# Even tiles transposed among their own pair's lookups, the next pair's first lookups inside the odd gram, and a new order of the first pair

### What does this kernel compute?

```python
e = jnp.stack([tbl_0[ids[:, 0]], ..., tbl_25[ids[:, 25]]], axis=1)      # 2048 x 26 x 128
combined = jnp.concatenate([dense[:, None, :], e], axis=1)              # 2048 x 27 x 128
interactions = jnp.einsum('bfd,bgd->bfg', combined, combined)
z = jnp.concatenate([dense, interactions[:, _TRIU_I, _TRIU_J]], axis=1) # 128 + 351
h = jnp.concatenate([z, dense], axis=1)
h = jnp.maximum(h @ W_top1 + b_top1, 0.0)                               # 512
h = jnp.maximum(h @ W_top2 + b_top2, 0.0)                               # 256
y = h @ W_top3
```

### What was edited?

Three things are altered, each on the lists of all engines that take part. An even tile's flips stand among the lookups of its own pair, as L0 L1 F0 F1 L2 F2 L3 F3 L4, where before they stood together after L2 (pairs 0 to 2) or between the pieces of the odd gram of the pair before (pairs 3 to 7). The first lookup group of the next pair stands inside and behind the odd gram. In the first pair the order is `FIRST_ORDER`, VectorE marks ahead of each split instead of after it, the row numbers are loaded ahead of the first table, and ScalarE marks half tables 6, 7, 12, 13 and now 18, the second pair of them at other places among its casts and copies. `places_of`, by which the gathers are paced, follows the new order.

```diff
-LOOK_FIRST = 3
-EARLY = 3
-MARKED_BY_ACT = (3, 6)
+MARKED_BY_ACT = (6, 7, 12, 13, 18)
+FIRST_ORDER = ("L0", "L1", "F0", "L2", "F1", "F2", "L3", "F3", "L4")
...
         for i in range(pairs):
-            early = LOOK_FIRST
-            turns += [("look", i, k) for k in range(early)]
-            turns += [("flip", 2 * i, k) for k in range(GROUPS)] if i < EARLY else []
-            turns += [("look", i, k) for k in range(early, LOOK_GROUPS)]
+            if i == 0:
+                turns += [("look", 0, int(w[1])) if w[0] == "L" else ("flip", 0, int(w[1])) for w in FIRST_ORDER]
+                turns += [("flip", 1, k) for k in range(GROUPS)]
+                continue
+            turns += [("look", i, 0), ("look", i, 1), ("flip", 2 * i, 0), ("flip", 2 * i, 1), ("look", i, 2)]
+            turns += [("flip", 2 * i, 2), ("look", i, 3), ("flip", 2 * i, 3), ("look", i, 4)]
             turns += [("flip", 2 * i + 1, k) for k in range(GROUPS)]
-            turns += [("flip", 2 * i + 2, k) for k in range(GROUPS)] if EARLY <= i + 1 < pairs else []
...
-        BY_ACT = [2 * s + x for s in MARKED_BY_ACT for x in range(2)]
+        BY_ACT = list(MARKED_BY_ACT)
...
-                if i:
+                if i == 1:
+                    by_act = len([h for h in BY_ACT if h < 2 * of.stop])
+                    sp.wait_ge(s_marked, 2 * of.stop - by_act)
+                    sp.wait_ge(s_marked_first, by_act)
+                elif i:
                     sp.wait_ge(*marked(i - 1, 2 * of.stop - 1))
...
             load_columns(0, columns_in(0))
+            sp.dma_start(row_no[:, :, :], row_numbers).then_inc(s_rows, 16)
             load_table(0)
-            sp.dma_start(row_no[:, :, :], row_numbers).then_inc(s_rows, 16)
...
-                def next_flip(k):
-                    if i + 1 >= EARLY:
-                        flip(2 * i + 2, k)
-
                 layer(i - 1, H1C)
                 gram(2 * i + 1, 0)
-                next_flip(0)
                 pair_rows(2 * i)
                 gram(2 * i + 1, 1)
-                next_flip(1)
+                look_up(i + 1, 0, (0,))
+                gram(2 * i + 1, 2)
                 layer(i - 1, H1C + 1)
-                gram(2 * i + 1, 2)
-                next_flip(2)
                 gram(2 * i + 1, 3)
-                next_flip(3)
                 third_layer(i - 1)
+                look_up(i + 1, 0, (1,))
...
             for i in range(pairs):
-                looking_up(i, range(1 if i == 1 else 0, LOOK_FIRST))
                 if i == 0:
-                    pe.wait_ge(s_ident, 16)
-                if i < EARLY:
-                    for k in range(GROUPS):
-                        flip(2 * i, k)
-                looking_up(i, range(LOOK_FIRST, LOOK_GROUPS))
-                if i == 0:
+                    for w in FIRST_ORDER:
+                        if w[0] == "L":
+                            look_up(0, int(w[1]))
+                            continue
+                        if w == "F0":
+                            pe.wait_ge(s_ident, 16)
+                        flip(0, int(w[1]))
...
+                look_up(i, 1)
+                if i >= 2:
+                    pair_rows(2 * i - 1)
+                flip(2 * i, 0)
+                flip(2 * i, 1)
+                look_up(i, 2)
+                if i == 1:
+                    pair_rows(1)
+                flip(2 * i, 2)
+                look_up(i, 3)
+                flip(2 * i, 3)
+                look_up(i, 4)
...
-            for s in range(LOOKED_UP):
-                split_lo(s)
-                if s == 0:
-                    dve.wait_ge(s_rows, 16)
+            dve.wait_ge(s_rows, 16)
+            for s in range(LOOKED_UP - 1):
                 for h in (2 * s, 2 * s + 1):
                     if h not in BY_ACT:
                         mark(0, h)
+                split_lo(s)
+
+            split_lo(LOOKED_UP - 1)
+            mark(0, HALVES - 1)
...
-                if s in MARKED_BY_ACT:
-                    mark_first(2 * s)
-                    mark_first(2 * s + 1)
-                if s == IN_FEATS + 1:
+                if s == 3:
+                    mark_first(6)
+                    mark_first(7)
+                if s == 6:
 
                     act.wait_ge(s_lo, IN_FEATS)
                     keep_looked(0, 0)
-                if s == IN_FEATS + 3:
+                    mark_first(12)
+                if s == 7:
                     keep_looked(0, 1)
-            keep_looked(0, 2)
+                    keep(0, 0)
+                    keep_looked(0, 2)
+                    mark_first(13)
+                if s == 8:
+                    keep(0, 1)
             keep_dense(0)
-            for i in range(pairs):
-                if i:
-                    keep_lookups(i, range(LOOK_FIRST))
-                if i < EARLY:
-                    keep_all(2 * i)
-                keep_lookups(i, range(LOOK_FIRST, LOOK_GROUPS))
-                if i == 0:
-                    keep_all(1)
-                    continue
+            keep(0, 2)
+            mark_first(18)
+            keep_looked(0, 3)
+            keep(0, 3)
+            keep_looked(0, 4)
+            keep_all(1)
+            for i in range(1, pairs):
...
```

More of the change, by code:

```diff
@@ L245, in flips @@
             def flips(t, k):
-                return [(s_flip, GROUPS * t + k + 1, 0.7)] if t % 2 or EARLY <= t // 2 < pairs else []
-            even, odd, following = 2 * i, 2 * i + 1, 2 * i + 2
-            places = [looks(h) for h in range(HALVES)] + part_of_layers(0)
+                return [(s_flip, GROUPS * t + k + 1, 0.7)]
+            even, odd = 2 * i, 2 * i + 1
+            places = [looks(h) for h in range(0 if i == 0 else 4, 8)] + flips(even, 0) + flips(even, 1)
+            places += [looks(h) for h in range(8, 12)] + flips(even, 2) + [looks(h) for h in range(12, 16)]
+            places += flips(even, 3) + [looks(h) for h in range(16, HALVES)] + part_of_layers(0)
             places += [piece(even, 0)] + flips(odd, 0) + part_of_layers(1) + [piece(even, 1)] + flips(odd, 1)
             places += [piece(even, 2)] + flips(odd, 2) + part_of_layers(2) + [piece(even, 3)] + flips(odd, 3)
[L252 to L255, removed]
+            places += part_of_layers(3) + part_of_layers(H1C) + [piece(odd, 0), piece(odd, 1)]
+            following = [(s_looked, HALVES * (i + 1) + h + 1, 1.15) for h in range(4) if i + 1 < pairs]
+            places += following[0:2] + [piece(odd, 2)] + part_of_layers(H1C + 1) + [piece(odd, 3)]
+            return places + part_of_layers(H1C + H2C) + following[2:4]
         reached = []
@@ L467, in third_layer @@
                 last.then_inc(s_mm, 1)
[L469 to L475, removed]
             def even_gram(i):
@@ L686, in keep_y @@
                 nc.scalar.copy(y_sb[:, r % 2, :], mlp_ps[:, 0, 0:Y]).then_inc(s_act, 1)
[L688 to L700, removed]
             def keep_all(t, groups=range(GROUPS)):
@@ L730, in _ @@
                 nc.scalar.copy(hi[s][0:R[s], :, :], waiting(s)[0:R[s], :, :]).then_inc(s_hi, 1)
-                if s in MARKED_BY_ACT:
-                    mark_first(2 * s)
-                    mark_first(2 * s + 1)
-                if s == IN_FEATS + 1:
+                if s == 3:
+                    mark_first(6)
+                    mark_first(7)
+                if s == 6:
                     act.wait_ge(s_lo, IN_FEATS)
                     keep_looked(0, 0)
-                if s == IN_FEATS + 3:
+                    mark_first(12)
+                if s == 7:
                     keep_looked(0, 1)
-            keep_looked(0, 2)
-            keep_dense(0)
-            for i in range(pairs):
-                if i:
-                    keep_lookups(i, range(LOOK_FIRST))
-                if i < EARLY:
-                    keep_all(2 * i)
-                keep_lookups(i, range(LOOK_FIRST, LOOK_GROUPS))
-                if i == 0:
-                    keep_all(1)
-                    continue
+                    keep(0, 0)
[3 more added lines that the diff above has]
+                    keep(0, 1)
+            keep_dense(0)
+            keep(0, 2)
[5 more added lines that the diff above has]
+            for i in range(1, pairs):
+                if i == 1:
+                    keep_pairs(0)
+                act.wait_ge(s_gram, PIECES * 2 * i)
+                keep_looked(i, 0)
+                keep_dense(i)
+                keep_looked(i, 1)
+                if i >= 2:
+                    keep_pairs(2 * i - 1)
+                keep(2 * i, 0)
+                keep(2 * i, 1)
+                keep_looked(i, 2)
+                if i == 1:
+                    keep_pairs(1)
+                keep(2 * i, 2)
+                keep_looked(i, 3)
+                keep(2 * i, 3)
+                keep_looked(i, 4)
                 if i == 1:
@@ L760, in _ @@
                 if i + 1 < pairs:
-                    if i + 1 >= EARLY:
-                        keep_all(2 * i + 2, range(0, 1))
                     keep_pairs(2 * i)
```

(4 more changed lines are left out.)

### Where does the old version spend its time?

The page is one execution under the profiler, slowest core; times in us unless marked ns, Lnnn a source line. Parts: engine busy times, 40 slices in busy tenths (PEclk is TensorE's granted clock), DMA queues, the critical chain, the costliest instruction groups (busy, mean ns, idle before and its releaser), DMA issues.

```text
span 379.7 us, 14259 instructions
## 1 busy us (share of the span) xinstructions
PE 351.1 (92%) x6336; PEld 316.5 (83%) x6336; DVE 257.0 (68%) x732; ACT 135.6 (36%) x222; POOL 245.7 (65%) x260
## 2 busy tenths in 40 slices
PE   0786988999999997999999999999999999999996
PEld 0675877988799885998899887998889988998886
DVE  2999898914998086980899439990799619991220
ACT  2897222334133342213432244213433243322332
POOL 5777777777777777777777676676677666730000
PEclk9999999999999998999999999999999999999999
DMA  7974522142222322223222311223122312210000
GB/s 230 413 272 126 197 54 60 50 126 55 57 54 72 107 52 63 78 59 119 52 53 56 113 51 52 77 51 119 52 53 51 118 51 53 52 35 3 3 2 2
DMA packets 14014, 31.73 MB, mean 84 GB/s; under 512 B 5389, under 2 KB 6413, under 8 KB 13954
## 3 DMA queue, kind: packets, MB, share of 16 engines
q0 software_dynamic: 8192, 16.79, 16.5%
q1 hardware_dynamic: 5762, 14.04, 10.4%
HBM read 30.81 MB, written 0.01 MB: 81 GB/s over the span
## 4 chain that ended last, share of the span: by engine, by line
PE 73%; DVE 13%; ACT 5%; issue 3%; DMA 3%; POOL 1%; SPq 1%; DVEq 0%
PE flip_ps L395 30%; PE gram_ps L417 12%; DVE marks L603 11%; PE mlp_ps L446 11%; PE flip_ps L375 8%; PE mlp_ps L455 7%; PE mlp_ps L448 4%; DMA feats<-small_rows 2%; ACT marks L718 2%; ACT hi L730 2%; PE pairs_ps L428 1%; POOL emb L357 1%; DMA emb<-tbl,idx 1%; ACT feats L650 1%; DVE dots L581 1%
## 5 line engine op out<-in xcount | busy, mean ns | idle before, releaser
L357 POOL DMA_INDIRECT emb<-tbl,idx x256 | 245.5, 959 | 91.2 <-issue 55.8
L603 DVE TENSOR_SCALAR marks<-id_cols,row_no 125x256 fp32r<-125x256 int16 x672 | 207.0, 385 | 4.4 <-PE flip_ps L395 4.4
L395 PE MATMUL flip_ps<-marks,hi 125*128 125x256 f32 x688 | 169.3, 288 | 14.0 <-DVE marks L603 13.9
L395 PE MATMUL flip_ps<-marks,lo 125*128 125x256 f32 x688 | 165.9, 283 | 0.2 <-issue 0.2
L395 PEld LDWEIGHTS flip_ps<-marks,hi 125*128 125x128 f32 x688 | 131.3, 191 | 17.9 <-issue 15.1
L395 PEld LDWEIGHTS flip_ps<-marks,lo 125*128 125x128 f32 x688 | 131.5, 191 | 0.0
L581 DVE STREAM_TRANSPOSE dots<-gram_ps 128x864 f32<-128x864 f32 (+1 forms) x32 | 25.3, 827 | 97.1 <-PE gram_ps L417 97.1
L650 ACT COPY feats<-flip_ps 128x512 f32<-128x512 f32 x40 | 33.1, 827 | 120.4 <-PE flip_ps L395 117.5
L417 PEld LDWEIGHTS gram_ps<-feats 128*27 128x27 f32 x4096 | 44.5, 104 | 23.3 <-issue 20.4
L567 ACT COPY feats<-flip_ps 128x512 f32<-128x512 f32 x64 | 44.8, 722 | 45.9 <-PE flip_ps L375 45.9
L417 PE MATMUL gram_ps<-feats 128*27 128x27 f32 x4096 | 53.6, 192 | 5.1 <-issue 4.0
(11 more groups left out here) (25 smaller groups left out, 67.3 us busy)
## 6 DMA issues: line engine op xcount, KB each, us to landing
emb<-tbl,idx POOLq DMA_INDIRECT x256
id_cols<-ids_in_pairs SPq DMA_DIRECT2D x6, 640.0 KB
feats<-small_rows SPq DMA_DIRECT2D x5, 512.0 KB, 7.5
id_cols<-ids_in_pairs SPq DMA_DIRECT2D x4, 256.0 KB, 6.0
dense_sb<-dense_columns SPq DMA_DIRECT2D x4, 256.0 KB, 9.2
w1p_sb<-w_pairs SPq DMA_DIRECT2D x1, 702.0 KB
hT<-small_rows SPq DMA_DIRECT2D x1, 640.0 KB, 12.4
w1p_sb<-small_rows SPq DMA_DIRECT2D x1, 640.0 KB, 14.7
```

The source lines that it names most:

```text
L357: nc.gpsimd.indirect_dma_start(emb[:, v, (f - 1) * P:f * P], None, tables[order[f - 1]][:, :], bass.IndirectOffsetOnAxis(ap=idx[:, t, orde ...
L395: last = nc.tensor.matmul(flip_ps[:, m % FLIP_BANKS, 2 * (s % 2):2 * (s % 2) + 2, :], part[s][0:R[s], half * x + c, :], marks[0:R[s], MARK ...
L603: last = nc.vector.tensor_scalar(marks[0:R[s], MARKS_AT[h] + c, :], id_cols[0:R[s], s, :], row_no[0:R[s], s, half * x + c:half * x + c + 1 ...
```

### What were the times without the change?

| what | value |
|---|---|
| time, median of 3 runs | 380.72 us (379.66 to 381.41) |
| the profiled execution's own time | 382.16 us |
| its span | 379.7 us |
| TensorE busy (PE) | 351.1 us, 92% |
| VectorE busy (DVE) | 257.0 us, 68% |
| GpSimd busy (POOL) | 245.7 us, 65% |
| ScalarE busy (ACT) | 135.6 us, 36% |
| TensorE idle until marks came, whole span | 13.9 us in 4 waits, the longest 10.9 |
| TensorE idle until a ScalarE copy freed a bank | 3.1 us in 3 waits |
| TensorE idle until a gather landed | 2.6 us in 1 wait |
| TensorE busy in 0 to 20, 20 to 40, 40 to 60 us | 7.76, 15.28, 16.78 us |
| TensorE busy in 102 to 144, 144 to 186, 186 to 228 us | 41.97, 39.30, 41.82 us |
| TensorE's granted clock in the same three | 1.00, 0.96, 1.00 |

### Did it help?

New time over old: 0.996, so close to no change.

The changed kernel takes 379.21 us (median of 20 runs, 377.46 to 381.23) against 380.89 us before (20 runs, 379.04 to 383.01): 1.7 us less, a ratio of 0.996 with a 95% interval of 0.9943 to 0.9977. The forecast was 374.5 us, between 371.5 and 378.0. The gain is real and lies outside the range; it is about a quarter of the 6.2 us forecast.

A forecast was written before the change was run, and what follows sets the result against it. The prediction took TensorE, busy 92% of the span, to bound the kernel. Its gains 1.8 + 0.7 + 3.2 + 0.5 = 6.2 us took 380.7 to 374.5 us, between 371.5 and 378.0.

The forecast's parts named there:

- The first and second pair: Start: earlier marks bring the last lookup 1.8 us earlier; flips spread over lookups remove TensorE's wait for a free bank, 0.7 us.
- that of tile 3: Gathers early on: tile 3's last group lands near 87.4 us, wanted at 90.39, so up to 3 us of lead is free.
- The fourth pair's stall: Even flips asked ahead of their gathers wait for one landing at 147.6 us; asked some 15 us later, they save 3.2 us.
- The later pairs: Flips among the lookups give VectorE time to mark; 0.1 us for each of five pairs, 0.5 us in all.

### Why the forecast of a 6 us gain was wrong

**What was measured.** 379.21 us against 380.89, a ratio of 0.996 (0.9943 to 0.9977). The main cause of so small a gain is VectorE, in the later pairs. There, in the changed order, the lookups end when VectorE has written the last of 58 marks, which it starts only after it has laid out the odd gram. From the layout to the next first layer that takes some 21.9 us in the fifth to the seventh pair in both orders. What the change takes out of this stretch of TensorE's list saves nothing there, and what it puts ahead of it costs. With six marks a pair left out the changed kernel fell by 4.5 us, to 374.75, and the kernel before, treated alike, by 1.7 us, to 379.49. So with marks out of the way the same change is worth 4.7 us, against 1.7 with all of them. In the profiles the periods of the third and the fifth to eighth pair lose 2.2 us by the change with all marks and gain 0.4 us with fewer.

**The first and second pair: the lead was forecast at 2.5 us (1.8 + 0.7).** The lead came, and in about this size. In the profiles the changed kernel is 2.8 us ahead where the third pair's period begins (77.63 against 80.42 us); five executions of kernels with the one start or the other agree (80.42, 81.15, 82.04 us and 77.63, 79.60 us). With the flips already moved, the new first pair took the time from 382.06 to 379.21 us. The parts were not those of the forecast. VectorE starts its marks at 5.62 us and those of the second pair at 40.96 instead of 44.06, 3.1 us sooner where 1.8 were forecast. ScalarE, given five half tables to mark, made TensorE wait 1.9 us for its marks in the first pair, and 1.5 us for its copies where it had been 3.1. What I left out is the gather of tile 1: I checked only that of tile 3, and the chain of the changed kernel runs through GpSimd's gathers up to 49.0 us, where TensorE waits 1.74 us for the last group of tile 1. With four gathers taken away the waits vanished, but the kernel was only 1.3 us quicker (377.95), within the noise of the two; so this step cost little.

**The fourth pair's stall: forecast 3.2 us.** Right in kind and 2.7 us in the profiles (46.71 to 43.99 us), but too large: in the medians, moving this one block of flips alone gave 379.81 against 380.80 us (ratio 0.9977, 0.9945 to 1.0009), 1.0 us. Gathers ran at one per 1.25 us until about 185 us, and the one awaited landed at 147.6 to 148.8 us in three kernels that asked for it early, though their starts differ by 2 us; an execution whose start is late loses less to it. That would explain the size, since the profile that I read had an early start; that it explains all of it is not shown, as with marks left out the fourth pair still gained 3.0 us between two profiles. This also ties the parts together: with the new first pair alone, the lead became waiting, TensorE's granted clock was 0.92 from 144 to 186 us of that profile, where it was 0.96 before, and the kernel took 382.04 us, slower than before (1.0027).

**The later pairs: forecast 0.5 us less. This is the step that failed, in sign.** I had written that flips among the lookups "give VectorE time to mark". They do not: VectorE's list puts the layout of the odd gram ahead of the marks of half table 7 and on, so its 58 marks can't begin before the gram has ended, however early the first lookups free their room. With fewer marks TensorE needs only 20.8 to 21.1 us for that stretch in the new order, and 21.3 to 21.6 us in the old one, from the fifth pair on. VectorE holds both near 21.9 us, so the new order waits more: late starts of TensorE behind missing marks add up to 2.5 us in the changed kernel's last six pairs and to 0.6 us before. In front of the stretch the changed order has 16 lookup matmuls (2.1 us) in place of flips (three groups of 0.59 us ahead of the last gram piece, one behind it), so that the gram ends 0.30 us later in the sixth pair, and 0.1 us in the fifth and the seventh. The five periods other than the fourth pair's are 2.2 us longer in the profile. Tried alone, with the first pair as before, the new order of the later pairs took 382.06 us against 381.20 (1.0046, 1.0013 to 1.0079), though it removes the stall. Against the kernel that removes only the stall its six periods are 2.9 us longer, and its median is 1.8 us more. So a gain of 0.5 us was forecast and a loss of some 2 us was measured.

The three measured terms, a lead of 2.6 us at the start (the means of the five executions above), 1.0 us for the stall and 1.8 us lost in the later pairs, come to 1.8 us, near the 1.7 measured. They are taken from different kernels, so their sum is an estimate.

**Why I did not see it.** I took TensorE's idle time for its waiting. The waits for marks after the start came to nothing in that view, and the busy share was over 99% (21.53 of 21.61 us in the changed kernel's stretch). But a lookup matmul is recorded as 0.28 us long while the next one starts 0.12 us after it, so a wait of 0.1 or 0.2 us disappears under the record. In the sixth pair of the changed kernel the starts are 0.26 and 0.35 us apart at the last two changes of half table. By the Trainium skill, "Perfetto Trace Analysis", section "Tensor Engine Instruction (MATMUL, LD_WEIGHTS)", the end of a TensorE record is estimated, not observed. The records here agree with it: matmuls that start every 0.12 us all have the same 0.28 us. The chain of waits had shown it already: before the change it passes through 47 and 11 marks in the fifth and seventh pair (14.27 and 3.59 us from 195.16 us on), which a VectorE with time to spare could not have caused. There, too, two starts are 0.29 and 0.35 us apart.

**What stays open.** The profiles account for 3.3 us and the medians for 1.7; each profile is one execution, and the times of single runs of one kernel spread over 4 us. The eighth pair's period is 1.3 us longer after the change (44.33 against 42.99 us), 0.96 us of it a pause of TensorE in the gram for which the profile shows no releaser. All eight profiles have this pause, 16.6 to 17.2 us behind the first layer: 0.2 to 0.8 us in the four whose later pairs have the order of before, 0.7 to 1.1 us in the other four. What makes it, and whether the order lengthens it, is not shown. A VectorE that marks ahead of the layout was not tried.

### What carries over to other kernels?

Where two engines take turns, find the stretch that the other engine needs from the last common event and compare it with your own: an item moved out of a stretch that the other engine sets saves nothing, and moved ahead of the common event it costs time there. Read TensorE's waits from the starts of its instructions and from the chain, not from its idle time. And do not add the gains of an early start and of a removed stall from one profile, if the stall ends at a time that a third engine fixes: the two are one lead, and whichever part comes alone may bring nothing.

### What did the runs show of the hardware?

TensorE's granted clock was lower behind the longer waits for a gather. From 144 to 186 us it was 1.00 where no wait fell, 0.96 with one wait of 1.9 or of 2.6 us, and 0.92 with waits of 0.9 and 3.6 us; there 64 lookup matmuls took 9.86 us instead of 7.70, so that the stall cost more than its length. A wait of 1.7 us near 49 us, in the changed kernel, left it at 1.00 from 40 to 70 us; one of 1.8 us, in the changed kernel with fewer marks, came with 0.94 in the same stretch.

The first lookup matmul behind another kind of work has its successor 0.20 to 0.23 us behind it instead of 0.12 us; behind a wait for marks, with no other work between, it is 0.22 us too. With five changes of kind in a pair against two this is worth some 0.3 us (an estimate, 3 x 0.1). Flips gain by standing together or among lookups: eight transposes took 1.02 us from their start to the next matmul's and four among lookups 0.36 us, where four between grams take 0.59 us in the chain. An example from the changed kernel's timeline (start us, us, engine, line, operation, count):

```profile
237.72 1.04 PE L381 MATMUL flip_ps<-ident,emb 128*128 128x128 f32 x8
238.74 0.39 PE L401 MATMUL flip_ps<-marks,hi 125*128 125x256 f32 x1
238.97 0.28 PE L401 MATMUL flip_ps<-marks,lo 125*128 125x256 f32 x1
```
